# First attention fed with transposed x, centred query weights and keys by pairs; expert splits and one down product moved

**Trace summary.** The page is one execution under the profiler, slowest core; times in us unless marked ns, Lnnn a source line. Parts: engine busy times, 40 slices in busy tenths (PEclk is TensorE's granted clock), DMA queues, the critical chain, the costliest instruction groups (busy, mean ns, idle before and its releaser), DMA issues. The chain is left out here.

```text
span 918.2 us, 19072 instructions
## 1 busy us (share of the span) xinstructions
PE 831.0 (90%) x6491; PEld 721.2 (79%) x6491; DVE 639.6 (70%) x1643; ACT 433.0 (47%) x877; POOL 420.5 (46%) x453
## 2 busy tenths in 40 slices
PE   5899999999999999999999777994889999908996
PEld 5788898888889888888987655773779889907885
DVE  3667777767776776777676723778488788506996
ACT  3564464546445545545554413332155655405663
POOL 0365555455555545555554611004314666523665
PEclk9999999999999999999999976996599999957999
DMA  6101101101110110011011015110345455335652
GB/s 242 48 2 53 41 12 53 46 12 47 51 40 11 51 51 22 29 51 40 11 35 36 13 34 217 38 38 1 93 142 135 130 152 108 40 60 156 194 171 91
DMA packets 50709, 64.28 MB, mean 70 GB/s; under 512 B 9953, under 2 KB 47202, under 8 KB 48994
## 3 DMA queue, kind: packets, MB, share of 16 engines
q1 hardware_dynamic: 44514, 55.22, 18.4%
q0 software_dynamic: 6144, 8.39, 5.4%
HBM read 46.81 MB, written 16.79 MB: 69 GB/s over the span
## 5 line engine op out<-in xcount | busy, mean ns | idle before, releaser
L511 POOL TENSOR_TENSOR a_prob<-a_prob,a_negmax 128x480 f32<-128x480 f32 x128 | 123.5, 986 | 193.1 <-DVE a_negmax L630 193.1
L519 POOL TENSOR_TENSOR a_prob<-a_prob,a_rden 128x480 f32<-128x480 f32 x128 | 124.9, 997 | 2.0 <-DVE a_rden L640 2.0
L544 DVE TENSOR_TENSOR a_otl<-ap_pv,a_oth 128x512 fp32r<-128x512 f32 x64 | 44.2, 691 | 88.1 <-ACT a_oth L459 88.1
L466 ACT ACTIVATE a_prob<-a_prob 128x480 f32<-128x480 f32 x128 | 74.0, 602 | 55.6 <-POOL a_prob L511 55.6
L451 ACT COPY a_pt<-ap_t 120x512 f32<-120x512 f32 x128 | 69.3, 589 | 51.1 <-PE ap_t L370 51.1
L357 PEld LDWEIGHTS ap_sim<-a_kt,a_qt 64*128 64x128 f32 x1024 | 62.3, 188 | 24.5 <-issue 24.2
L621 DVE TENSOR_TENSOR a_prob<-ap_sim,a_bias 128x480 f32<-128x480 f32 x128 | 77.6, 647 | 3.3 <-PE ap_sim L357 3.3
L267 PE MATMUL ap_job<-a_xnh,a_wqhi 128*128 128x256 f32 x256 | 76.8, 300 | 2.6 <-DVE a_wqlo L544 1.9
L370 PE MATMUL ap_t<-ident,a_prob 128*120 128x128 f32 x512 | 71.8, 283 | 6.5 <-POOL a_prob L519 6.5
L630 DVE TENSOR_REDUCE a_negmax<-a_prob 128x4 f32<-128x480 f32 x128 | 76.9, 642 | 0.0
L357 PE MATMUL ap_sim<-a_kt,a_qt 64*128 64x120 f32 x1024 | 74.1, 284 | 0.0
(11 more groups left out here) (254 smaller groups left out, 2144.7 us busy)
## 6 DMA issues: line engine op xcount, KB each, us to landing
expert_raw<-in_we SPq DMA_DIRECT2D x8, 1536.0 KB, 7.2
a_xin<-in_x SPq DMA_DIRECT2D x16, 256.0 KB, 2.9
a_xres<-in_x SPq DMA_DIRECT2D x16, 256.0 KB, 2.7
x<-a_x SPq DMA_DIRECT2D x16, 256.0 KB, 3.2
xn<-a_xn SPq DMA_DIRECT2D x16, 256.0 KB, 2.2
l_x<-x SPq DMA_DIRECT2D x16, 256.0 KB, 3.0
l_xr<-x SPq DMA_DIRECT2D x16, 256.0 KB, 2.7
out<-l_res SPq DMA_DIRECT2D x16, 256.0 KB, 2.2
```

What stands on the lines that cost most here:

```text
L466: nc.scalar.activation(ap, ap, ACT.Exp, scale=DH ** -0.5).then_inc(exped, 1)
L511: nc.gpsimd.tensor_tensor(ap, ap, negmax[g % 2][:, odd, :].unsqueeze(2).to_broadcast([P, TT * 2, J]), ALU.add).then_inc(shifted, 1)
L519: nc.gpsimd.tensor_tensor(ap, ap, rden[g % 2][:, odd, :].unsqueeze(2).to_broadcast([P, TT * 2, J]), ALU.mult).then_inc(normed, 1)
```

**Timings so far.**

- time, median of 3 runs (lowest to highest): 921.0 us (919.63 to 921.41)
- time of the profiled execution, and its span: 920.05 us, 918.2 us
- busy: TensorE, VectorE, ScalarE, GpSimd: 90%, 70%, 47%, 46% of the span
- steady stretch 60 to 460 us (a batch takes 32.0 us): TensorE busy: 400.0 us, clock granted in full
- the same stretch: VectorE, ScalarE, GpSimd busy: 292.9, 208.2, 211.2 us
- first scores of batch 0 start on TensorE: 30.35 us
- expert subtraction on GpSimd in routing: 626.02 us, two instructions, 9.14 us
- last expert's rows: first half scaled by 801.85 us, second by: 804.5 us
- last matmul of the experts; first matmul of the second layer: 803.34 us; 823.78 us

**Computes.**

```python
def _L0_xattn_ref(x, context, mask, Wq, Wkv, Wout, b_out):
    q = x @ Wq.T
    kv = context @ Wkv.T
    k, v = jnp.split(kv, 2, axis=-1)
    ...
    sim = jnp.einsum('bhid,bhjd->bhij', q, k) * SCALE
    sim = jnp.where(mask[:, None, None, :], sim, max_neg)
    attn = jax.nn.softmax(sim, axis=-1)
    out = jnp.einsum('bhij,bhjd->bhid', attn, v)
    out = out.transpose(0, 2, 1, 3).reshape(B, Nq, HEADS * DIM_HEAD)
    return out @ Wout.T + b_out
...
    x = x + _L0_xattn_ref(_layernorm(x, axis=-1), ctx_1024, mask_BxS2_bf1, ...)
    x = x + _L0_ffn_ref(_layernorm(x, axis=-1), ...)      # 8 experts, each takes its 512 best tokens
    x = x + _L1_xattn_ref(_layernorm(x, axis=-1), ctx_1024, ctx_1024, ...)
    x = x + _L1_ffn_ref(_layernorm(x, axis=-1), ...)
```

**Modification.** In the first attention x comes in a second time, transposed by the host's layout, and goes to the q product raw, split in two float32r parts. The mean of a row is taken out through the weights: at the start the mean of each query weight column over the input width is made with a matmul by a constant matrix and subtracted. The row's 1/sigma and the head scale go into the exponential as its scale, one instruction for each tile of 128 rows. The normalised copy of x, its transposes and their split are gone. Keys are made with split matmuls for two batches at once (240 columns). The jobs of even and odd batches have different orders. Weights are loaded and split in pieces. VectorE takes the sums of the earlier group before it adds the mask to the next, and GpSimd normalises before it subtracts the maximum. In routing the split of the up weights of experts 0 and 1 is cut in eight parts and made between the readings of the second attention's keys, ahead of the all-partition maximum. In the last turn of the experts the down product of expert 6 comes after the first quarter of expert 7's up product, and its outputs with it.

```diff
-        wk = sb("wk", [P, KD, INNER])
-        stage = [sb(f"stage{n}", [P, KD * INNER]) for n in range(2)]
+        wk = [sb(f"wk{s}", [P, KD, INNER], F32R) for s in ("hi", "lo")]
+        stage = [sb(f"stage{n}", [P, KD, INNER // 2]) for n in range(2)]
+        average = sb("average", [P, P])
...
-        ctxt = [sb(f"ctxt{n}", [P, KD, J]) for n in range(2)]
-        ctxh = [sb(f"ctxh{n}", [P, KD, J], F32R) for n in range(2)]
-        ctxl = [sb(f"ctxl{n}", [P, KD, J], F32R) for n in range(2)]
+        ctxt = sb("ctxt", [P, KD, 2, J])
+        ctxh = sb("ctxh", [P, KD, 2, J], F32R)
+        ctxl = sb("ctxl", [P, KD, 2, J], F32R)
         mask8 = sb("mask8", [P, B * J], U8)
         bias = sb("bias", [P, B, J], BF16)
-        xn = sb("xn", [P, TT, D])
-        xnh = sb("xnh", [P, KD, S], F32R)
-        xnl = sb("xnl", [P, KD, S], F32R)
+        xt = [sb(f"xt{n}", [P, KD, S]) for n in range(2)]
+        xth = [sb(f"xth{n}", [P, KD, S], F32R) for n in range(2)]
+        xtl = [sb(f"xtl{n}", [P, KD, S], F32R) for n in range(2)]
         qt = [sb(f"qt{n}", [P, MI, S]) for n in range(2)]
-        kt = [sb(f"kt{n}", [P, MI, J]) for n in range(2)]
+        kt = sb("kt", [P, MI, 2, J])
...
-        JOBS = [[("xt", 1, 0), ("k", 1, 0), ("k", 1, 1)],
-                [("q", 1, 0), ("q", 1, 1), ("x1t", -2, 0)],
-                [("q", 1, 2), ("y", -1, 0), ("v", 1, 0)],
-                [("q", 1, 3), ("v", 1, 1), ("gate", -2, 0)]]
-        PARTS = {"xt": 1, "v": 2, "k": 2, "q": 4, "y": 1, "x1t": 1, "gate": 1}
-        flat = [job for step in JOBS for job in step]
-
-        def job_bank(g, n):
-            return job_ps[(3 * g + n) % 2]
+        JOBS = ([[("k", 0, 2), ("k", 0, 3), ("q", 1, 0)],
+                 [("q", 1, 1), ("q", 1, 2), ("x1t", -2, 0)],
+                 [("y", -1, 0), ("v", 1, 0)],
+                 [("q", 1, 3), ("v", 1, 1), ("gate", -2, 0)]],
+                [[("q", 1, 0), ("q", 1, 1)],
+                 [("q", 1, 2), ("q", 1, 3), ("x1t", -2, 0)],
+                 [("y", -1, 0), ("k", 1, 0)],
+                 [("k", 1, 1), ("v", 1, 0), ("v", 1, 1), ("gate", -2, 0)]])
+        PARTS = {"v": 2, "k": 2, "q": 4, "y": 1, "x1t": 1, "gate": 1}
...
+            load_x(Batch(0, 0))
+            for name in ("q0", "q1", "q2", "q3"):
+                load_piece(name)
+            load_context(Batch(0, 0))
+            for name in ("k0", "k1", "k2", "k3"):
+                load_piece(name)
+            load_rows(Batch(0, 0))
+            load_x(Batch(0, 1))
+            load_piece("v0")
+            load_piece("v1")
+            sp.dma_start(mask8[:, :], io["mask"].rearrange("(a b) j -> a (b j)", a=1).to_broadcast([P, B * J])).then_inc(mask_in, 16)
+            load_rows(Batch(0, 1))
             sp.dma_start(bout[:, :], io["bout"].rearrange("(a c) -> a c", a=1).to_broadcast([P, D])).then_inc(small_in, 16)
             sp.dma_start(wgt[:, :, :], io["wgt"]).then_inc(small_in, 16)
-            sp.dma_start(mask8[:, :], io["mask"].rearrange("(a b) j -> a (b j)", a=1).to_broadcast([P, B * J])).then_inc(mask_in, 16)
-            sp.wait_ge(w_lo, 1)
-            sp.dma_start(stage[0][:, :], io["wot"]).then_inc(w_in[0], 16)
+            load_piece("o0")
+            load_piece("o1")
...
+            pe.wait_ge(average_set, 1)
+            for n in range(4):
+                pe.wait_ge(w_in[PIECES[n]], 16)
+                for k in range(KD):
+                    last = nc.tensor.matmul((t_ps + pv_ps)[n][:, 0:256], average[:, :],
+                                            raw(PIECES[n])[:, k, :], start=k == 0, stop=k == KD - 1)
+                last.then_inc(mean_made, 1)
...
-                if kind == "xt":
-                    pe.wait_ge(xn_done, b.n + 1)
-                    for t in range(TT):
-                        for k in range(KD):
-                            last = nc.tensor.transpose(bank[:, k * S + t * P:k * S + (t + 1) * P],
-                                                       xn[:, t, k * P:(k + 1) * P], ident[:, :])
...
                 elif kind == "k":
                     if part == 0:
-                        pe.wait_ge(ctx_in[p], 16 * (b.turn + 1))
-                        if not b.at_least(1):
-                            pe.wait_ge(wk_in, 16)
-                    for m in range(4):
+                        pe.wait_ge(ctx_lo, b.turn + 1)
+                    for m in range(2):
+                        mi = 2 * part + m
+                        cols = slice(mi * P, mi * P + P)
                         for k in range(KD):
-                            mi = 4 * part + m
-                            last = nc.tensor.matmul(bank[:, m * J:(m + 1) * J], wk[:, k, mi * P:(mi + 1) * P],
-                                                    ctxt[p][:, k, :], start=k == 0, stop=k == KD - 1)
+                            last = mm3(bank[:, m * 2 * J:(m + 1) * 2 * J], (wk[0][:, k, cols], wk[1][:, k, cols]),
+                                       (ctxh[:, k, :, :].rearrange("p a j -> p (a j)"), ctxl[:, k, :, :].rearrange("p a j -> p (a j)")),
+                                       k == 0, k == KD - 1)
...
+            lead_x(Batch(0, 0))
+            for name in ("q0", "q1", "q2", "q3"):
+                lead(name)
+            lead_context(Batch(0, 0))
+            lead("k0")
...
-            def exps(b, g):
+            def exps(b, g, odd):
                 n = nth(b, g)
-                for odd in range(2):
-                    act.wait_ge(shifted, 2 * n + odd + 1)
-                    ap = prob[g % 4][:, odd, :, :]
-                    nc.scalar.activation(ap, ap, ACT.Exp, scale=DH ** -0.5).then_inc(exped, 1)
+                if g == 0 and odd == 0:
+                    act.wait_ge(rstd_done[0], b.n + 1)
+                act.wait_ge(shifted, 2 * n + odd + 1)
+                for t in range(TT):
+                    ap = prob[g % 4][:, odd, 2 * t:2 * t + 2, :]
+                    last = nc.scalar.activation(ap, ap, ACT.Exp, scale=rstd_x[b.par][:, t:t + 1])
+                last.then_inc(exped, 1)
...
-                    if not beta.at_least(0) and g == 0:
-                        staged_leading(0)
-                    if b.real():
-                        exps(b, g1)
-                    job(beta, g, 2)
+                        if b.real():
+                            exps(b, g1, n)
...
+                    if not beta.at_least(0):
+                        for name in (("k1",), ("k2", "k3"), ("v0", "v1"), ())[g]:
+                            lead(name)
+                        if g == 1:
+                            lead_x(Batch(0, 1))
+                    if not beta.at_least(1) and beta.at_least(0) and g >= 2:
+                        lead(f"o{g - 2}")
+                    c = beta.shift(2)
+                    if g == 1 and c.real() and c.at_least(2):
+                        lead_x(c)
+                    c = beta.shift(1)
+                    if g == 1 and c.par == 0 and c.real() and c.at_least(2):
+                        lead_context(c)
...
-                    if b.real():
-                        shift(b, g1)
                     if g == 0 and beta.shift(-1).real():
                         normalise(beta.shift(-1), GROUPS - 1)
                     if g and b.real():
                         normalise(b, g - 1)
-                    if g == 2 and beta.shift(2).real() and beta.shift(2).at_least(1):
-                        rsqrt(0, beta.shift(2))
+                    if b.real():
+                        shift(b, g1)
+                    if g == 2 and beta.shift(1).real() and beta.shift(1).at_least(1):
+                        rsqrt(0, beta.shift(1))
...
+                if which == 0:
+                    if b.at_least(1):
+                        dve.wait_ge(rstd_done[0], b.n)
+                    nc.vector.tensor_scalar(var[0][:, :], mv[0][:, :, 1], float(DH), DH * EPS, ALU.mult, ALU.add).then_inc(var_done[0], 1)
...
+            def centre(name):
+
+                n = PIECES.index(name)
+                dve.wait_ge(mean_made, n + 1)
+                whole = raw(name)
+                nc.vector.tensor_tensor(whole, whole, (t_ps + pv_ps)[n][:, 0:256].unsqueeze(1).to_broadcast([P, KD, 256]),
+                                        ALU.subtract).then_inc(centred, 1)
+
+            def rest(name):
+
+                dve.wait_ge(w_hi, PIECES.index(name) + 1)
+                lower(piece(name, 1), raw(name), piece(name, 0), w_lo)
...
+            centre("q0")
+            centre("q1")
+            rest_x(Batch(0, 0))
+            rest("q0")
+            centre("q2")
+            rest("q1")
+            centre("q3")
+            rest("q2")
+            rest("q3")
+            rest_context(Batch(0, 0))
+            for name in ("k0", "k1", "k2", "k3"):
+                rest(name)
             dve.wait_ge(x_in[0], 16)
             statistics(0, Batch(0, 0), xin[0])
-            split_context(Batch(0, 0))
-            normal_x(Batch(0, 0))
+            rest_x(Batch(0, 1))
+            rest("v0")
```

(153 more changed lines are left out.)

152 lines of the change are left out of this document (74 added, 78 removed).

**After the run.** Change in run time: +7.9%.

The changed kernel takes 992.8 us (median of 4 runs, 989.5 to 997.8) beside 920.5 us before: a ratio of 1.079, 95% interval 1.0742 to 1.0838. It is 72 us slower. The forecast was 886 us.

A forecast was written before the change was run, and what follows sets the result against it. TensorE was taken to set the time in the first attention, so work leaving its stream shortens it. From 921 us, less 22, 6, 4 and 4.5, plus 3 for stalls, came 887.5; 886 us was expected, range 870 to 902.

The forecast's parts named there:

- 3 us for stalls: First attention: VectorE, ScalarE and GpSimd have a quarter to a half free, so the new order costs little; 3 us allowed.
- Keys: First attention: 24 split matmuls of 240 columns a batch take about 2.7 us instead of 3.7, saving 1.0 us.
- the 1.4 forecast: First attention, each batch: 0.4 us less from dropped transposes of normalised x and 1.0 us less from the keys.
- 22 forecast before stalls: First attention: a batch loses 0.4 and 1.0 us on TensorE; over 16 batches 22 us.
- the gains of the forecast: Whole kernel: 22 us in the first attention, 6 at the start, 4 in routing, 4.5 at the end.
- The forecast slower end: First attention keys: 240-column split matmuls take about 0.46 us each, 11 us a batch, kernel near 1,010 us; slower: 0.08.
- the forecast's sum of 887.5 us: Whole kernel: 921 - 22 + 3 - 6 - 4 - 4.5 = 887.5 us.
- Start: Before the first attention's scores: transposed x and split pieces bring them from 30.35 to 24 us, 6 us less.
- Routing: Two VectorE comparisons beside GpSimd's expert subtraction: moving it frees 7.9 us, but disturbs the bit search; 4 us counted.
- Tail: End of the experts: expert 6's down product runs earlier, so the last expert's scatter waits less; 4.5 us less.

**Why the prediction was wrong.**

The main cause of the slower time is the new order inside a group: VectorE takes the sums of the earlier group before it masks and takes maxima of the next, and GpSimd normalises before it subtracts the maximum. With the old order put back on these two engines, and all else of the change kept, the kernel takes 899.8 us instead of 992.8. The new order put alone into the kernel before makes it 952.3 us instead of 919.1. So the order costs 33 us by itself, and the other 60 only together with the rest of the change: with the new order kept and the exponentials as before (a kernel that leaves out the second tile's own 1/sigma) it took 957.3 us, so that 35 of the 60 hang on the exponentials' new form.

The step that failed was this one of the prediction: VectorE, ScalarE and GpSimd have a quarter to a half of their time free, so the new order should cost little, 3 us for stalls. It cost 93 in the changed kernel. Free time says whether an engine has too much work; it says nothing of a ring of waits. Here VectorE's rest of the attention output waits for ScalarE's copy, which stands behind the exponentials, these wait for GpSimd's shift, that waits for VectorE's maxima, and in VectorE's order the maxima stand behind the rest of the output of the group before. A turn of this ring took 6.5 us in the kernel before (VectorE's rest of the output starts at 252.31 and 258.83 us); ScalarE waits for TensorE's q product in it, so the ring alone was no longer than that. With the change the turn in the same place took 8.1 us (210.36 and 218.46), and with the old order put back 6.6. The change put the sums and their reciprocal, 1.34 us, into it. It also made the two exponentials longer (0.88 us each in two instructions, before 0.60 us in one) and put a 0.56 us copy between them. Four turns of 8.1 us make 32.4 us, more than the 30.7 us that TensorE needs for a batch, and the one turn of a batch with VectorE's other work in it (statistics, splits, residual) took 9.8 to 12.3 us. So TensorE waited.

Both halves of the order belong together. With only GpSimd's half put back the kernel took 973.2 us. With only VectorE's half put back it took 1,124.3 us: GpSimd's normalisation then waits for sums that come after the maxima, and the shift behind it waits as well, a turn of 10.3 to 10.5 us. Putting the output product second in its group, so that TensorE has another product ahead of it, gave 1,003.4 us: its place is not the cause.

The wait cost more than its length. Over 13 batches one took 36.3 us on average, 5.6 more than with the old order. TensorE's idle time from 60 to 460 us rose from 2.2 us with the old order to 42.4, which is 3.7 us a batch. The other 1.9 us are busy time: the same work took longer, and in those 400 us the granted clock is 0.93 to 0.94 instead of 1.00. Where it waited for the output product it fell idle at 215.8 us. From 218.0 to 224.7 us the granted clock was 0.50, its level of 1.2 GHz, and matmuls of 256 columns started 0.21 us apart instead of 0.12.

What held:
- Keys: a split matmul of 240 columns starts 0.11 us after the last one, so the 24 of a batch take 2.7 us. Together with the dropped transposes a batch fell from 31.9 to 30.7 us where the order did no harm, 1.2 us for the 1.4 forecast. But the gain counts for the 13 or so steady batches only, not for 16: from the first scores to the end of the first attention it was 14 us, against 22 forecast before stalls.
- All parts of the change but the order together: 19 us (899.8 us beside 919.1), where the gains of the forecast add up to 36.5. The time of 899.8 us lies inside the forecast's range of 870 to 902 us, but only near its upper end: the gains were counted almost twice too high.
- The forecast slower end, keys at 0.46 us a matmul and a kernel near 1,010 us, named a time near the measured one by another mechanism, which did not happen: that it comes near is chance. Nor do its terms add up to it: 16 batches of 11 us for the keys instead of 2.7 make the forecast's sum of 887.5 us about 1,020.

What else was sized wrongly, all small beside the order:
- Start: the first scores came 2.1 us earlier (28.25 for 30.35 us), not 6. The q product starts at 11.93 instead of 18.29 us, but then goes on in step with ScalarE's and VectorE's splits and copies.
- Routing: the stage got 2.2 us shorter, not 4, and the same code varies by as much. The stretched comparisons are indeed back at 0.37 and 0.69 us, which frees 7.9 us. Given back are 4.0 us in which VectorE waits for the all-partition maximum: GpSimd starts it 6.6 us after the last subtraction, with nothing in the trace that it waits for, where before it started without delay. The bit search, which now has the subtraction beside its last part, is 2.6 us longer: VectorE instructions of two columns that take 0.16 us elsewhere take up to 1.11 us in it.
- Tail: the last expert's scatter starts 1.1 us later in its stage, not 4.5 us earlier; in the traces of the other runs with this part of the change it starts 150.8 to 152.3 us into the stage, without it 150.9 and 152.0, so the gain is nothing. It no longer waits for expert 6's scatter (done at 871.6), but for its own rows until 877.8. Expert 6's down product used to lie between the last up product and the last down product and covered the last gating there (the making of the hidden rows that the last down product reads). Without it TensorE waits 2.4 us for ScalarE, and from 873.4 to 876.5 us it runs at a granted clock of 0.50.

This wait in the changed kernel's list of waits (us in total, times, longest us):

```profile
PE ep_y L1379 <- ACT e_hh L1493: 2.4, 1, 2.4
```

Left open: what GpSimd does in the 6.6 us before the maximum, and why the same routing and expert code varies by 1 to 3 us from trace to trace.

**What to carry to other kernels.**

Before an instruction is moved ahead in an in-order engine, follow the waits from it around all engines back to the same instruction of the next round: the length of that ring, times its turns, is a bound of its own, and busy shares do not show it. Here no engine but TensorE was busy for more than 64% of the span. Work that nobody in the ring needs (here sums and normalisation) belongs in the gap in which the engine waits for the ring. A job that covers another chain's latency can't be taken away for nothing: expert 6's down product had hidden 2.4 us of gating.

**What the runs showed of the hardware.**

- Three idle gaps of TensorE in the changed kernel, of 3.5, 2.4 and 1.0 us, each came before a stretch at a granted clock of 0.50, though TensorE had been nearly full ahead of the gap. The first gap began at 215.8 us and the clock was 0.50 from 218.0, with TensorE still idle, to 224.7. The second ended at 872.1 us, with 0.50 from 873.4 to 876.5. The third ended at 237.2 us, with 0.50 from 238.5 to 241.6, so that even a gap of 1.0 us was followed by slow matmuls.
- Two bfloat16 comparisons on VectorE took 4.08 and 4.87 us beside two GpSimd subtractions of about 4.57 us each, and 0.37 and 0.69 us without them. In the changed kernel a two-column VectorE instruction started beside a GpSimd subtraction of 1.28 us, took 1.11 us instead of 0.16 and ended with it, at 675.4 us. The Trainium skill, "SBUF — State Buffer", section "SBUF: two separate sides", says that VectorE and GpSimd share a port pair as an exclusive lock for a whole instruction, and that a VectorE instruction with two inputs in SBUF is among those that need it. The traces agree: these VectorE instructions have both inputs in SBUF, the first comparison ends at 630.8 us, about when the first subtraction does (half of the pair's 9.14 us from 626.02), and the second at 635.7, 0.5 us after the second.
- A float32r matmul of 240 columns keeps the pace of one of 256: 0.11 and 0.12 us from start to start.
- The all-partition maximum on GpSimd began 6.6 us after the elementwise subtraction in front of it (5.6 us with the order put back), and without delay in the kernel before, where GpSimd had been idle for 60 us.
